# Mixed rows and gate weights split a tile a turn, spread products interleaved at the handover, a root per tile at the end on three engines

### What is the reference?

```python
def reference(x, ctx, mask, ...):
    x = x + xattn(_layernorm(x), ctx, ctx, mask, ...)      # 16 heads, 257 keys a sequence
    x = x + attn(_layernorm(x), ...)                       # 16 heads, RMS norm of q and k a head
    x = x + ffn(_layernorm(x), ...)
    return x

def ffn(x):                                                # x: [32, 32, 512]
    xp = pad(x, 1 row at both ends of each sequence)
    x_mixed = mix[0] * xp[:, :-2] + mix[1] * xp[:, 1:-1] + mix[2] * xp[:, 2:]
    h = einsum('bsd,pdm->bspm', x_mixed, W1) + b1          # 9 experts, 512 -> 128
    stacked = einsum('bspm,pmd->bspd', h, W2) + b2         # 128 -> 512
    scores = tanh(x_mixed @ Wo1 + bo1) @ Wo2 + bo2         # the gate
    weights = one_hot(argmax(scores, -1), 9)
    collapsed = einsum('bspd,bsp->bsd', stacked, weights)
    return _layernorm(x + collapsed, gamma, beta)
```

### What was edited?

The split of the first half's mixed rows is cut from one operation on 4 tiles to one on each tile, a turn after its mix: the high part stays on ScalarE, the low part goes from GpSimd to VectorE. The split of the gate weights is done one turn earlier, and its low part also goes from GpSimd to VectorE. VectorE's turns are written out instead of looped. In the drain `spread(0)` stands ahead of the last but one `weighted_sum`, `out_proj(NT + 2)` stands behind `hidden(2)` and `spread(2)`, and the splits of weights and hidden rows on ScalarE and VectorE are ordered to match. At the end the reciprocal root, which VectorE worked out for 4 tiles at once, becomes a power of each tile on GpSimd; tiles 0 and 2 of the half are normed on ScalarE and scaled on GpSimd, tiles 1 and 3 stay on VectorE. Some semaphores are shared between the two stages.

```diff
 # SyncE: stores at the end
-            for i, t in enumerate((0, 1, 2, 3, 6, 7, 4, 5)):
-                eng.wait_ge(fin, i + 1)
+            for t in range(NH):
+                eng.wait_ge(fin, t + 1)
+                eng.dma_start(out[t], y(t)).then_inc(stored, 16)
+            eng.wait_ge(fin0, 1)
+            eng.dma_start(out[NH], y(NH)).then_inc(stored, 16)
+            for i, t in enumerate((5, 7, 6)):
+                eng.wait_ge(fin, NH + i + 1)
                 eng.dma_start(out[t], y(t)).then_inc(stored, 16)
 # GpSimd
             mix(NT - 4)
-            eng.wait_ge(xmhi, 1)
-            eng.tensor_tensor(xm_lo[:, :, :], O_T[:, :, 0:HT], xm_hi[:, :, :].bitcast(F32), ALU.subtract).then_inc(xmlo, 1)
             head_norm(0, NT - 1)
-            eng.wait_ge(g_split, 1)
-            eng.tensor_tensor(g_lo[:, :, :], g_raw, g_hi[:, :, :].bitcast(F32), ALU.subtract).then_inc(g_split, 1)
             head_norm(1, NT - 1)
...
-            for t in range(2):
-                y_t = y(NH + t)
+            def y_root(t):
+                one = slice(t, t + 1)
                 eng.wait_ge(stats_made, NH + t + 1)
-                eng.tensor_scalar(y_t, y_t, mv4[:, t, 0:1], None, ALU.subtract).then_inc(centred, 1)
-                eng.wait_ge(centred, 2 * t + 1)
-                eng.tensor_tensor(y_t, y_t, gamma, ALU.mult).then_inc(centred, 1)
+                eng.tensor_scalar(tmp4[:, one], mv4[:, t, 1:2], LN_EPS, 1.0, ALU.add, ALU.mult).then_inc(root_step, 1)
+                eng.wait_ge(root_step, 2 * t + 1)
+                eng.tensor_tensor(rstd4[:, one], tmp4[:, one], power[:, one], ALU.pow).then_inc(root_step, 1)
+                eng.wait_ge(root_step, 2 * t + 2)
+                if t in (0, 2):
+                    eng.tensor_scalar(shift4[:, one], mv4[:, t, 0:1], rstd4[:, one], -1.0,
+                                      ALU.mult, ALU.mult).then_inc(shift4_made, 1)
+
+            def y_scale(t):
+                eng.wait_ge(normed, t // 2 + 1)
+                eng.tensor_tensor(y(NH + t), y(NH + t), gamma, ALU.mult).then_inc(centred, 1)
+
+            eng.wait_ge(fin, NH)
+            y_root(0)
+            y_scale(0)
+            y_root(1)
+            eng.wait_ge(centred, 1)
+            eng.tensor_tensor(y(NH), y(NH), x_nat[:, NH, :], ALU.add).then_inc(fin0, 1)
+            y_root(2)
+            y_root(3)
+            y_scale(2)
 # TensorE
                 eng.wait_ge(g_split, 2)
-                eng.wait_ge(xmlo, hf + 1)
+                eng.wait_ge(xmlo, NH + hf)
...
             hidden(1)
+            spread(0)
             weighted_sum(NT + 1)
-            spread(0)
             spread(1)
-            out_proj(NT + 2)
             hidden(2)
             spread(2)
+            out_proj(NT + 2)
             z3_transposes(NT + 1)
 # ScalarE
+            def xm_split_tile(u):
+                cols = slice(u * P, (u + 1) * P)
+                eng.wait_ge(mix_made, u + 2)
+                eng.activation(xm_hi[:, :, cols], O_T[:, :, cols], ACT.Copy).then_inc(xmhi, 1)
...
             for it in range(3, NT):
                 body(it)
+                if it >= NH:
+                    xm_split_tile(it - NH)
+                if it == NT - 2:
+                    g_hi_split()
             qk_evac(NT)
             z3_make(NT)
-            xm_split(0)
             square(NT, 0)
             exps(NT)
-            eng.wait_ge(ex_in, 6 * 16)
-            eng.activation(g_hi[:, :, :], g_raw, ACT.Copy).then_inc(g_split, 1)
             square(NT, 1)
...
             choice_evac(0)
             w_split(1)
-            w_split(2)
+            spread_evac(0)
             o2_split(NT + 1)
-            z3_make(NT + 1)
-            spread_evac(0)
             hidden_split(0)
             spread_evac(1)
+            z3_make(NT + 1)
             hidden_split(1)
+            w_split(2)
+            spread_evac(2)
+            hidden_split(2)
             eng.wait_ge(proj_done, NT)
             eng.activation(b2_hi, b2, ACT.Copy).then_inc(b2_split, 1)
             z3_make(NT + 2)
-            spread_evac(2)
             mix_parts(NT + 1)
-            hidden_split(2)
...
+            for t in (0, 2):
+                eng.wait_ge(shift4_made, t // 2 + 1)
+                eng.activation(y(NH + t), y(NH + t), ACT.Identity, bias=shift4[:, t:t + 1],
+                               scale=rstd4[:, t:t + 1]).then_inc(normed, 1)
 # VectorE
+            def xm_lo_tile(u):
+                cols = slice(u * P, (u + 1) * P)
+                eng.wait_ge(xmhi, u + 1)
+                eng.tensor_tensor(xm_lo[:, :, cols], O_T[:, :, cols], xm_hi[:, :, cols].bitcast(F32),
+                                  ALU.subtract).then_inc(xmlo, 1)
...
-            steps(eng, body)
+            for it in range(NT):
+                body(it)
+                if it > NH:
+                    xm_lo_tile(it - NH - 1)
+                if it == NT - 1:
+                    eng.wait_ge(g_split, 1)
+                    eng.tensor_tensor(g_lo[:, :, :], g_raw, g_hi[:, :, :].bitcast(F32), ALU.subtract).then_inc(g_split, 1)
...
             v_evac(NT)
+            xm_lo_tile(NH - 1)
             o2_split(NT)
+            head_norm(NT - 1, 1)
             w_split(0)
-            head_norm(NT - 1, 1)
             take_x2(NT + 1)
...
             w_split(1)
+            hidden_made(0)
             o2_split(NT + 1)
-            hidden_rows(0)
+            hidden_rest(0)
+            hidden_rows(1)
             w_split(2)
-            hidden_rows(1)
+            hidden_rows(2)
             take_x2(NT + 2)
             x2_stats(NT + 2, ch)
             eng.wait_ge(b2_split, 1)
             eng.tensor_tensor(b2_lo, b2, b2_hi.bitcast(F32), ALU.subtract).then_inc(b2_split, 1)
-            hidden_rows(2)
             w_split(3)
...
             for t in range(NH):
                 y_take(1, t)
                 y_stats(1, t)
-                if t == 2:
-                    y_centre(1, t)
-            y_centre(1, NH - 1)
-            y_deviations()
-            for t in (2, 3, 0, 1):
-                if t < 2:
-                    eng.wait_ge(centred, 2 * t + 2)
+                if t == 1:
+                    y_centre(1, 1)
+            y_centre(1, 3)
+            for t in (1, 3):
+                eng.wait_ge(root_step, 2 * t + 2)
                 y_end(1, t)
+            eng.wait_ge(centred, 2)
+            eng.tensor_tensor(y(NH + 2), y(NH + 2), x_nat[:, NH + 2, :], ALU.add).then_inc(fin, 1)
```

More of the change, by code:

```diff
@@ L85, in build @@
         whi, wlo = sem("whi"), sem("wlo")
-        cross_attention(nc, io, x_nat, ident, O_T, raw, W_hi, W_lo, bv, bo, o_b, o_first, w_in, whi, wlo)
+        seen = sem("pe_seen"), sem("dve_seen"), sem("pool_seen")
+        cross_attention(nc, io, x_nat, ident, O_T, raw, W_hi, W_lo, bv, bo, o_b, o_first, w_in, whi, wlo, seen)
         Wp_hi, Wp_lo = sb("Wp_hi", [P, CT * D], F32R), sb("Wp_lo", [P, CT * D], F32R)
         self_attention_and_experts(nc, io, out, x_nat, ident, O_T, raw, W_hi, W_lo, Wp_hi, Wp_lo, bv, bo, o_b, o_first,
-                                   w_in, whi, wlo, ln3)
+                                   w_in, whi, wlo, seen, ln3)
 def three(eng, out, a_hi, a_lo, b_hi, b_lo, first, last):
@@ L96, in three, with cross_attention @@
     return eng.matmul(out, a_hi, b_lo, start=False, stop=last)
-def cross_attention(nc, io, x_nat, ident, O_T, raw, W_hi, W_lo, bv, bo, o_b, o_first, w_in, whi, wlo):
+def cross_attention(nc, io, x_nat, ident, O_T, raw, W_hi, W_lo, bv, bo, o_b, o_first, w_in, whi, wlo, seen):
     with ExitStack() as ctx:
@@ L173, in cross_attention @@
         ident_made, heads_made = sem("ident_made"), sem("heads_made")
+        pe_seen, dve_seen, pool_seen = seen
         s_done, masked_made, exp_done, rinv_made, probs_made = (sem(n) for n in ("s_done", "masked_made", "exp_done", "rinv_made", "probs_made"))
@@ L176, in cross_attention @@
             sem(n) for n in ("dt_made", "pb_done", "ot_made", "tr_done", "pt_act", "pt_dve", "pv_done", "o_out"))
-        s_seen, s_ready = sem("s_seen"), sem("s_ready")
-        first_made, ov_made, o_seen, x0_made = sem("first_made"), sem("ov_made"), sem("o_seen"), sem("x0_made")
+        first_made, ov_made = sem("first_made"), sem("ov_made")
         block = ctx.enter_context(nc.Block())
@@ L240, in with_bv @@
                 eng.wait_ge(o_out, 2 * (n + 1))
-                eng.sem_inc(o_seen, 1)
+                eng.sem_inc(pool_seen, 1)
                 eng.tensor_tensor(O_T[:, :, cols], O_T[:, :, cols], bv[:, :].unsqueeze(2).broadcast_to([P, CT, 2 * S]),
@@ L246, in with_bo @@
                 x_t = x_nat[:, bass.ds(t, 1), :]
-                eng.tensor_tensor(x_t, x_t, bo[:, :].unsqueeze(1), ALU.add).then_inc(x0_made, 1)
+                eng.tensor_tensor(x_t, x_t, bo[:, :].unsqueeze(1), ALU.add)
             pair(0)
@@ L353, in scores @@
                     need(eng, pt_dve, 2 * n)
-                eng.sem_inc(s_ready, 1)
+                eng.sem_inc(pe_seen, 1)
                 for k in range(4):
```

(32 more changed lines are left out.)

### What does the profiler show before the change?

One profiled execution on the slowest core, in us unless ns is written; L12 is line 12 of the kernel. 1 busy time (PEld: TensorE's weight loads), 2 busy tenths in 40 slices (PEclk: granted clock), 3 DMA queues, 4 the chain that ended last, 5 costly groups with the idle time before them and its releaser, 6 DMA issues. The chain is left out here.

```text
span 791.7 us, 20456 instructions
## 1 busy us (share of the span) xinstructions
PE 751.6 (95%) x8258; PEld 587.8 (74%) x8258; DVE 390.5 (49%) x942; ACT 335.9 (42%) x690; POOL 187.7 (24%) x245
## 2 busy tenths in 40 slices
PE   5999999999999999999999999799999989999994
PEld 4777778778877877787788777677877766677673
DVE  5544434343443344243424546756667675633546
ACT  4435444443444344444435455224554545521210
POOL 0001000010010010010100202555777770692002
PEclk9999999999999999999999999999999999999998
DMA  9211110011011101101120114120000022100011
GB/s 331 71 48 55 54 55 23 33 53 53 0 53 53 53 0 53 53 1 52 53 49 4 53 53 108 66 84 3 0 0 4 2 69 80 41 1 0 1 54 53
DMA packets 9471, 37.05 MB, mean 47 GB/s; under 512 B 2633, under 2 KB 2889, under 8 KB 6482
## 3 DMA queue, kind: packets, MB, share of 16 engines
q1 hardware_dynamic: 9426, 36.42, 13.6%
HBM read 34.32 MB, written 2.10 MB: 46 GB/s over the span
## 5 line engine op out<-in xcount | busy, mean ns | idle before, releaser
L94 PE MATMUL pj<-W_hi 128*128 128x512 f32 x512 | 209.1, 408 | 9.7 <-DVE W_lo L594 9.7
L96 PE MATMUL pj<-W_lo,W_hi 128*128 128x512 f32 x512 | 201.2, 393 | 0.0
L95 PE MATMUL pj<-W_hi,W_lo 128*128 128x512 f32 x512 | 200.4, 391 | 0.0
L94 PEld LDWEIGHTS pj<-W_hi 128*128 128x128 f32 x512 | 96.8, 189 | 40.7 <-issue 22.4
L96 PEld LDWEIGHTS pj<-W_lo,W_hi 128*128 128x128 f32 x512 | 96.7, 189 | 21.4
L95 PEld LDWEIGHTS pj<-W_hi,W_lo 128*128 128x128 f32 x512 | 97.0, 189 | 17.9
L235 POOL COPY q_b<-Q_T 128x128 f32 (+1 forms) x32 | 9.3, 291 | 415.8 <-PE tp L358 348.9
L492 ACT ACTIVATE K<-pj,bk 128x512 f32<-128x512 f32 x64 | 44.1, 690 | 136.1 <-PE pj L96 136.1
L654 DVE CUSTOM_DVE_ANT_0 m_flat<-sc,mask 128x257 f32<-128x257 f32 x64 | 25.3, 425 | 115.4 <-PE tp L358 94.1
L507 ACT ACTIVATE p_flat<-m_flat,nmax 128x257 f32<-128x257 f32 x128 | 63.8, 501 | 24.5 <-DVE nmax L654 24.5
L499 ACT ACTIVATE V<-pj 128x512 f32<-128x512 f32 x64 | 38.2, 598 | 73.7 <-PE pj L96 71.8
(11 more groups left out here) (287 smaller groups left out, 1329.3 us busy)
## 6 DMA issues: line engine op xcount, KB each, us to landing
raw<-ctx_dram SPq DMA_DIRECT2D x15, 1024.0 KB, 4.8
raw<-w_dram SPq DMA_DIRECT2D x6, 768.0 KB, 4.9
raw<-w_dram SPq DMA_DIRECT2D x4, 1024.0 KB, 4.8
x_nat<-x_dram SPq DMA_DIRECT2D x2, 1024.0 KB, 11.7
out_dram<-raw SPq DMA_DIRECT2D x8, 256.0 KB, 2.1
raw<-wk_dram SPq DMA_DIRECT2D x2, 512.0 KB, 5.4
p_flat<-ctx_dram SPq DMA_DIRECT2D x2, 512.0 KB, 6.8
m_flat<-wv_dram SPq DMA_DIRECT2D x1, 1024.0 KB, 9.9
```

The costliest lines, as they stand in the source:

```text
L94: eng.matmul(out, a_hi, b_hi, start=first, stop=False)
L95: eng.matmul(out, a_lo, b_hi, start=False, stop=False)
L96: return eng.matmul(out, a_hi, b_lo, start=False, stop=last)
```

### How long did it take before?

| what | value |
|---|---|
| time, median of 3 runs | 794.5 us (794.43 to 795.09) |
| the profiled execution's own time | 793.65 us |
| its span in the profile | 791.7 us |
| PE (TensorE matmul) busy | 751.6 us, 95% |
| PEld (TensorE weight load) busy | 587.8 us, 74% |
| DVE (VectorE) busy | 390.5 us, 49% |
| ACT (ScalarE) busy | 335.9 us, 42% |
| POOL (GpSimd) busy | 187.7 us, 24% |
| DMA | 37.05 MB, 47 GB/s on average |

### What happened to the run time?

The kernel needs nearly the same time, 0.46% less.

The kernel after takes 790.75 us (median of 5 runs, 789.83 to 792.18) against 794.43 us before (also a median of 5 runs, 793.49 to 795.09); the ratio is 0.9954, with a 95% interval of 0.9941 to 0.9968. That is 3.7 us faster, where 6.8 us was forecast. The profiled execution of after took 792.18 us, the longest of its five, with a span of 790.6 us; before, 793.65 us with a span of 791.7 us.

A forecast was written before the change was run, and what follows sets the result against it. TensorE was taken to bound the kernel where the change acts; 2.7 (early splits) + 0.5 (handover) + 2.3 (clock) + 1.3 (end) = 6.8 us faster, giving 787.7 us, range 785.0 to 790.6.

The forecast's parts named there:

- The early splits return 2.7 us of waiting: Drain and first gate: splits cut into tiles fall into earlier turns; about 0.6 us of waiting stays, some 2.7 us returns.
- the two waits of 1.95 and 1.43 us: TensorE's waits between 620 and 670 us for transposed probabilities, 1.9 us, and the gate weights' low part, 1.4 us.
- The reordered spread products hide 2 us: Handover: reordered spread products hide their evacuation, for which TensorE waited 2.4 us; worth about 2 us.
- gives 1.5 us back: Handover: the output projection runs straight into transposes waiting for VectorE's addition, behind the third hidden rows; costs 1.5 us.
- the 0.5 us that was forecast: Handover's term in the sum: about 2 us of evacuation hidden, 1.5 us given back behind the output projection.
- Most of the clock comes back, 2.3 us: Two 20 us stretches with clock 0.93 and 0.92, worth about 1.4 and 1.6 us; fewer gaps return 2.3 us.
- a condition of a slower kernel: The new wait behind the output projection keeps the clock low; with delayed last turns, about 797 us, chance of slower 0.03.
- The other condition of a slower kernel: VectorE's added subtractions delay each last turn by about 1 us; with the low clock, about 797 us, chance 0.03.
- Whatever is lost or saved between 620 and 670 us is handed on to the end: Drain and experts: TensorE is busy nearly all through, so what it loses between 620 and 670 us reaches the end.
- The end is 1.3 us shorter: Kernel's end: one root a tile overlaps with the statistics; it ends near 787.7 instead of 789.03, 1.3 us earlier.

### Why was the prediction wrong?

The forecast was 787.7 us, 6.8 us faster; 790.75 us was measured, 3.7 us faster and just outside the range of 785.0 to 790.6 us. What made the kernel faster is, by the traces, mainly the early split of mixed rows and gate weights, which starts the first gate 2.81 us earlier, and the 1.0 us shorter end. What kept it from more, the main cause of the miss: the last output projection was moved so that TensorE runs from it straight into transposes, and VectorE's addition, which those transposes need, stood behind a weight split and the third hidden rows. TensorE stood still for 2.56 us, and its clock then fell to half. With that addition alone moved ahead of the third hidden rows the wait shrank to 0.93 us, no slow stretch stood behind it in the trace, and the kernel took 786.55 us, 4.2 us below the whole change.

*The early splits return 2.7 us of waiting.* Right in its mechanism and near in its size: counted from the drain's scores, the products of queries and keys at its start, the first gate starts 2.81 us earlier. That the number fits so well is partly luck. The wait that stays ahead of the gate is 0.92 us, where about 0.6 was said, so the two waits of 1.95 and 1.43 us return 2.46 us; another 0.28 us comes from the weighted sum, which took 1.57 us behind the first of them and takes 1.29 now. The collision that made these waits shows before the change: while GpSimd subtracts the mixed rows for 4.59 us (629.96 to 634.55 us), VectorE's multiplication of the probabilities, started at 632.03, takes 3.07 us (timeline of before); the same operation takes 0.69 us one turn earlier.

```profile
632.03 3.07 DVE L1635 TENSOR_TENSOR e<-e,rs 128x512 f32<-128x512 f32 x1
```

The page "SBUF — State Buffer" of the Trainium skill, section "SBUF: two separate sides", says that an operation of GpSimd and one of VectorE with two inputs in SBUF share a pair of ports, and that whichever starts first holds it to its end. The trace agrees: VectorE ends 0.55 us after GpSimd does.

*The reordered spread products hide 2 us, and the new order at the handover (where the drain's last steps stand between the first experts) gives 1.5 us back.* The mechanism was right, but this term was mis-sized too, so that even its sign was wrong: the wait that is hidden measures 1.66 us, the new one 2.56 us, and the clock apart the new order costs 1.1 us instead of gaining 0.5. From the transposes behind the gate to those behind the output projection the pass takes 20.67 us before, of which 1.5 us is slow clock, and 20.26 us after, with none. With the early splits and the old order it takes 19.15 us in a trace that has no slow clock there, and with the new order and the addition moved 18.63 us: the order gains the 0.5 us that was forecast once the addition stands ahead.

*Most of the clock comes back, 2.3 us.* This step failed. The two slow stretches of before, 1.5 us each, did go. But the forecast itself had a new wait in its sum, and took from it only its length; that this wait could keep the clock low stood there as a condition of a slower kernel alone, and it came true. Behind that wait 1.52 us is lost at half clock. With ten unused matmuls put into the wait, and the transposes no earlier for it, the clock there stays at 1.00 in the trace and the 1.52 us are back at that place; the median fell by 0.7 us, to 790.01. A second slow stretch, 1.5 us near 729 us, stands in the trace of after and not in that of before. So between these two traces the clock returned nothing. The other condition of a slower kernel, last turns that VectorE's added subtractions delay, did not come true: from the scores two turns ahead of the drain's to the drain's own it is 34.50 us before and 34.47 after.

*Whatever is lost or saved between 620 and 670 us is handed on to the end.* Partly wrong. Of the gain 3.16 us is left between the traces at the fourth expert, and it does reach the ninth. Then 0.70 us goes at the second half's gate, which waits 1.07 us for VectorE's subtraction of 128x2048 (708.36 to 711.33 us). That takes 2.97 us, where it took 2.29 before the change. It meets two operations of GpSimd (timeline of after):

```profile
707.89 1.29 POOL L1087 TENSOR_TENSOR x_nat<-x_nat,bo 128x512 f32<-128x512 f32 x1
709.15 4.13 POOL L1084 TENSOR_SCALAR raw<-x_nat,ln 128x512 f32<-128x512 f32 x1
```

The second of them takes 2.08 us when it stands alone (at 705.72 us).

*The end is 1.3 us shorter.* Nearly right: 1.0 us between the traces. With the new end alone the kernel took 0.9988 of the time before (0.9978 to 0.9998).

The sum of the traces: 2.81 us for the gate, less 1.1 for the handover, nothing for the clock, less 0.7 at the second gate, and 1.0 for the end are 2.0 us. The spans differ by 1.1 us, as the trace of after reaches the drain's scores 0.92 us later. In the traces of six variants of the kernel these begin between 627.3 and 628.4 us, with the early splits and without. The trace of after is 0.95 us late already at the scores at 557 us, ahead of the first early split, and the trace of the kernel with the new end alone is 0.96 us late there; so this is not put down to the splits. The medians differ by 3.7 us: the traced execution of after lies 1.4 us above its median, and that of before 0.8 us below its own. Of the untraced executions only the span and the mean clock are on record: the shortest, of 789.83 us, has 0.993, the traced one 0.989. Which stretches of them differ was not seen.

How much of the time here is the clock shows best in the kernel that has the early splits alone. With the old handover behind them ten executions take from 789.6 to 796.4 us, median 793.9, and the mean clock goes with the time: 0.983 or 0.984 in the five of 795.3 us or more, 0.990 in the four of 791.4 us or less. (In the kernel before it does not: 0.984 and 0.990 stand beside 794.7 us alike.) With eleven unused matmuls in two waits of that handover, four take from 789.5 to 790.4 us, median 790.1. So the splits' gain was there in either case, and the slow clock behind two waits, 1.66 and 1.04 us in the trace, took all of it back in half of the executions, as far as one trace and the mean clocks tell. Whether the new order at the handover is worth having as it was built stays open: with the old order put back in the whole change the kernel took 793.06 us, a higher median, but from 788.9 to 795.2, and the intervals overlap. There too the mean clock goes with the time: 0.990 or 0.991 in the three executions of 789.8 us or less, 0.984 in the five of 793.9 us or more.

What else stays open is the slow stretch near 729 us. It is in the traces of the whole change, of the new end alone, of the early splits alone with their two waits empty and filled, and of the whole change with its 2.56 us wait filled; it is not in those of before, of the whole change with the old handover put back, and with the addition moved. The waits of 0.78 and 0.32 us right ahead of it are in all of them, so these alone do not settle it.

### What carries over to other kernels?

Where TensorE is the bottleneck, a wait costs its length and can cost more: here 1.5 us or more of half clock stood behind some of them (2.56 us), and none behind others (0.92 us ahead of the first gate, two of 1.42 us in the last turns). When a change moves a product, follow its result to the engine that reads it and look for what stands ahead in that engine's order: one line moved there was worth more than the whole change (4.2 beside 3.7 us). Read a gain of some microseconds from several executions and traces, since one slow stretch more or less hides it.

### What did the runs show of the hardware that was not expected?

Unused matmuls in a wait made a kernel faster: with the early splits alone it went from a median of 793.9 to 790.1 us with eleven of them, in four executions against ten. And the loss did not go with the length of a single wait: behind waits of 1.66 and 1.04 us the clock averaged 0.50 and 0.54 for ten microseconds (670 to 680 us of the kernel with the early splits alone), behind one of 2.56 us the matmuls were slow for only some 3 us.
